# A Mamba, mixture-of-experts and FFN layer: one group's projection work placed anew over four iterations

## Chip, cores and metric

One NeuronCore of a Trainium2 chip runs the whole layer. The metric is the time on the device in microseconds; of the kernel before three runs are known, with 1389.07 us as their median (1388.59 to 1393.22).

## What is computed

The input is x, 4 sequences of 1024 tokens with 256 features. The part that matters here is the Mamba block, which the kernel computes in chunks of 128 tokens:

```python
h = rmsnorm(x, norm_mamba_w)
z, xBC, dt = split(h @ in_proj_w.T)             # 512, 640 and 8 columns
xBC = silu(causal_conv4(xBC) + conv_b)          # 4 taps along the tokens
xs, B, C = split(xBC)                           # 512, 64 and 64
dt = softplus(dt + dt_bias); A = -exp(A_log)
state = state * exp(dt * A) + dt * xs * B       # a scan over the tokens
y = state . C + D * xs
h = rmsnorm(y * silu(z)) @ out_proj_w.T + x     # then gate logits, top 2 of 8 experts
```

After it come the experts (each token's two rows), a layer norm, an FFN with int8 weights and a second layer norm. These two later phases aren't touched by the change.

## The kernel before

**Groups, chunks, iterations.** The Mamba phase has 8 groups of 512 tokens; a group is 4 chunks of 128, and a sequence 2 groups (8 chunks). Each engine runs its own instruction list, written out by hand as a loop over `it`; nothing but semaphores orders the engines among each other. Iteration `it` does the scan of chunk `it` (`within`, `hand_on`, the y of that chunk, `out_proj` of the chunk before, `front` of the chunk after) and the tail of the chunk two before. Into the same four iterations a quarter each of the projections of a later group `g` is placed: `window(it)` (L139) gives `g` and the quarter `w`, 0 to 3. The work "ahead" therefore fills the gaps that the scan's chain leaves, and the order within an engine's list is what decides.

**The scan's chain.** PE: `within` (L623: state products, diagonal products L642, decay products L646), `out_proj` (L683), `front` (L659). VectorE (DVE): `middle` (L867: y_in L874, add L879, y_gated L886), `residual` (L920), `front` (L897: ending with the product of the decay mask and C.B, L912, called the mask product here), `hand_on` (L888). PE's `within` of the next iteration needs that product. ScalarE (ACT): `y_squares`, `b_out` (L440, a copy of B out of a PSUM bank, which waits for the mask product; left out for the last chunk of a sequence), `yt_out`, `h1_squares`, `normalize`. GpSimd (POOL): the powers of -0.5, the decayed state (L316), the indirect DMAs `send` (L333) of the normalized rows to their experts.

**The work ahead, for group g.** `squares` (ACT L374), `norm` (DVE L804: the moment, then GpSimd's power L303, then four multiplies L810), `transposes` (PE L555), `h_parts` (ACT L382 writes the high part, DVE L813 the low part), five `tile`s (PE L574) that ACT carries out (`raw_out` L407), `tap` (ACT L414), `convolve` (DVE L855, three steps L862), `conv_out` (ACT L421, Silu), `dt_proj`, `softplus` on ACT and DVE, which ends in `la` (L842), four `z_tile`s with `z_out`, `sums` (L601), and for each chunk c `spread` (POOL L308: la times a mask, into two buffers), `seg` (PE L612, two halves of 512 columns) and `seg_exp` (ACT L395), whose results are the decays. `route_a` (DVE L944) and `route_b` (L964) choose the experts of group g - 3.

**Where it stands before.** w0: seg of chunk 3 of the group before, transposes, h_parts, tiles 0 and 1. w1: tiles 2 to 4, dt, convolutions 0 and 1. w2: the z tiles, softplus, convolution 2, sends. w3: sums, seg 0 to 2, convolutions 3 and 4 (ahead of `middle` on DVE), squares and norm of the next group (the norm at the end).

**Banks.** Tiles, z tiles, seg and transposes share two PSUM banks, `proj_ps[0]` and `proj_ps[1]`; tile i takes bank `i % 2`, half h of every seg takes bank `1 - h`. The logits' `ranks` use a corner of bank 1. `sums` and dt share bank 3 with y, so they wait for y_gated and `within` in w2 waits for `softplus_in`. Every writer of a bank waits for the reader before it, as in

```python
def seg(g, c):
    q = CH * g + c
    pe.wait_ge(s["lat_ready"], q + 1)
    for h in range(2):
        if c == 0:
            pe.wait_ge(s["z_ready"], CH * g + 3 + h)
        else:
            pe.wait_ge(s["decay_ready"], 2 * q + h - 1)
```

Of the kernel before, what the change touches and what calls it, by code (L numbers as in the profile page):

```python
# [143 lines left out]
def mamba_phase(nc, io, dram, cst, routing):  # L144
    with ExitStack() as ctx:
# [105 lines left out]


# [44 lines left out]
        def _(pool):  # L297
# [46 lines left out]
            for it in range(-6, NQ + 2):  # L344
# [6 lines left out]
                if w == 2:  # L351
                    if 0 <= g - 3:
                        send(g - 3, (0, 1))
                if w == 3:
                    if ahead:
                        spread(g, 0)
                        spread(g, 1)
                    if 0 <= g + 1 < NG:
                        norm(g + 1)
                if w == 0 and 0 <= g - 1 < NG:  # L360
                    spread(g - 1, 3)
                if 0 <= it < NQ:
                    y_norm(it)
                if ahead and w == 3:
                    spread(g, 2)
# [7 lines left out]
        def _(act):  # L373
# [25 lines left out]
            def seg_exp(g, c):  # L399
                q = CH * g + c  # L400
                wait(act, s["intra_done"], q - DECAYS + 1)
                for h in range(2):
                    act.wait_ge(s["seg_done"], 2 * q + h + 1)
                    nc.scalar.activation(flat(decay[:, q % DECAYS, 4 * h:4 * h + 4]), proj_ps[1 - h][:], ACT.Exp)\
                        .then_inc(s["decay_ready"], 1)

            def raw_out(g, i):  # L407
# [3 lines left out]
                nc.scalar.activation(raw[:, g % 2, tile_of(i), TAPS - 1:], proj_ps[i % 2][:], ACT.Identity)\  # L411
# [68 lines left out]
            for it in range(-6, NQ + 2):  # L480
# [44 lines left out]
                if w == 0:  # L525
                    if 0 <= g - 3 < NG - 1:
                        rank_out(g - 3)
                    if ahead:
                        raw_out(g, 0)
                        tap(g, 0)  # L530
                        raw_out(g, 1)
                        tap(g, 1)
                if ahead and w == 1:
                    raw_out(g, 4)
                if ahead and w == 2:
                    z_out(g, 2)
                    z_out(g, 3)
                    tap(g, 4)
                if ahead and w == 3:
                    seg_exp(g, 1)  # L540
                    seg_exp(g, 2)
# [4 lines left out]
        def _(pe):  # L546
# [8 lines left out]
            def transposes(g):  # L555
                pe.wait_ge(s["xn_ready"], CH * (g + 1))
                for k in range(KD):
                    wait(pe, s["decay_ready"], 2 * CH * g - 1 + k)
# [15 lines left out]
            def tile(g, i):  # L574
# [5 lines left out]
                elif i == 1:  # L580
                    wait(pe, s["rank_read"], g - 2)
                else:
                    pe.wait_ge(s["raw_ready"], n - 1)
                col = COL_BC if i == 0 else COL_X + (i - 1) * P
                for k in range(KD):
                    r = split_mm(proj_ps[i % 2][:], w_hi[:, k, col:col + P], w_lo[:, k, col:col + P],
# [28 lines left out]
                for h in range(2):  # L615
                    if c == 0:
                        pe.wait_ge(s["z_ready"], CH * g + 3 + h)
                    else:
                        pe.wait_ge(s["decay_ready"], 2 * q + h - 1)
                    mm(proj_ps[1 - h][:], gt[:], flat(la_t[:, q % LA_T])[:, h * GT:(h + 1) * GT], start=True, stop=True)\  # L620
# [89 lines left out]
            def ranks(g):  # L710

                pe.wait_ge(s["hot_ready"], g + 1)
                pe.wait_ge(s["h_lo_ready"], min(KD * (g + 3) + 1, KD * NG))
                wait(pe, s["decay_ready"], min(2 * CH * (g + 3), 2 * CH * NG))
# [4 lines left out]
            for it in range(-6, NQ + 2):  # L719
# [1023 lines left out]
```

## Time and profile before

| what | us |
|---|---|
| median of three runs | 1389.07 |
| the profiled execution | 1391.1 |
| its span in the profile | 1389.5 |
| prologue, up to the first `within` (L642) | 77.8 |
| Mamba phase, up to about | 600 |
| PE busy in the whole span | 1157.4 (83%) |
| DVE, ACT, POOL busy | 728.5, 642.2, 378.9 |

The profile is one execution; its own time, 1391.1, lies 2.0 above the median of the runs. Times in the rows are microseconds from the start of the span unless marked ns. In a timeline row stand start, duration (from the first start to the last end where several are merged), engine, line, operation, result and operands, count, and in brackets the engine's idle time before it and who ended it. PE's instructions overlap, so its busy time is not a measure of its rate; a matmul that takes twice its usual time ran at half the clock.

### The profile page before, as it was taken

What the parts mean: (1) busy time and instruction counts of PE and PEld (TensorE: products, weight loads), DVE (VectorE), ACT (ScalarE), POOL (GpSimd) and SP (SyncE); (2) the same over time, 40 slices, a digit from 0 to 9 for tenths busy, and PEclk for the clock granted to TensorE, in tenths of its full rate; (3) what the DMA queues carried; (4) which work ended last, traced back from release to release, by engine and by line L of the source; (5) the groups of instructions that cost most, each with busy time, mean ns of one, the idle gap of its engine ahead of it and who ended that gap; (6) DMA issues with size and microseconds to landing.
All of it is one profiled execution on the core that took longest, in us unless ns stands there. A gap on an engine that the chain in (4) does not pass through costs nothing. (4 is left out here: it accounts for less than half of the span.)

```text
span 1389.5 us, 21916 instructions
## 1 busy us (share of the span) xinstructions
PE 1157.4 (83%) x7496; PEld 1017.8 (73%) x7497; DVE 728.5 (52%) x1630; ACT 642.2 (46%) x1292; POOL 378.9 (27%) x328
## 2 busy tenths in 40 slices
PE   1797979797979798802999999999999738887896
PEld 1475858585858586702999999999999726766785
DVE  2666767676767676634333332223333245677754
ACT  1654646364635453201544554554554314454443
POOL 0213234242424242343130321312300044222200
PEclk9899999899989999955999999999999959998898
DMA  2000101010201010127321212212211122121101
GB/s 96 5 4 1 35 1 66 0 66 0 66 1 66 0 50 1 46 84 272 106 98 45 106 45 98 105 45 106 98 45 45 66 93 72 46 73 64 47 16 46
DMA packets 40382, 80.83 MB, mean 58 GB/s; under 512 B 6656, under 2 KB 30080, under 8 KB 39040
## 3 DMA queue, kind: packets, MB, share of 16 engines
q0 software_dynamic: 7440, 35.66, 7.4%
q1 hardware_dynamic: 20640, 32.59, 7.1%
q10 hardware_dynamic: 12240, 11.80, 2.4%
q8 instruction: 33, 0.54, 0.2%
q14 instruction: 29, 0.24, 0.1%
HBM read 48.31 MB, written 30.67 MB: 57 GB/s over the span
## 5 line engine op out<-in xcount | busy, mean ns | idle before, releaser
L1306 DVE TENSOR_TENSOR e_h_lo<-e_bank,e_h_hi 128x512 fp32r<-128x512 f32 x148 | 102.4, 692 | 306.7 <-ACT e_bank L1191 306.7
L1246 PE MATMUL e_bank<-e_x_hi,e_w_hi 128*128 128x256 f32 x592 | 169.6, 287 | 3.2 <-DVE e_x_lo L1291 1.9
L1259 PE MATMUL e_bank<-e_w_hi,e_h_hi 128*128 128x256 f32 x592 | 171.4, 290 | 0.2
L1248 PE MATMUL e_bank<-e_x_hi,e_w_lo 128*128 128x256 f32 x592 | 168.7, 285 | 0.0
L1247 PE MATMUL e_bank<-e_x_lo,e_w_hi 128*128 128x256 f32 x592 | 168.7, 285 | 0.0
L1261 PE MATMUL e_bank<-e_w_hi,e_h_lo 128*128 128x256 f32 x592 | 167.5, 283 | 0.0
L1260 PE MATMUL e_bank<-e_w_lo,e_h_hi 128*128 128x256 f32 x592 | 167.4, 283 | 0.0
L1488 PE MATMUL f_bank<-f_x_hi,ffn_w 128*128 128x512 f32 x256 | 114.9, 449 | 33.4 <-DVE f_x_lo L1584 30.9
L862 DVE SCALAR_TENSOR_TENSOR conv<-raw,conv_w,conv 128x512 f32<-128x512 f32 x120 | 118.4, 992 | 13.1 <-ACT conv L418 9.8
L1246 PEld LDWEIGHTS e_bank<-e_x_hi,e_w_hi 128*128 128x128 f32 x592 | 114.9, 194 | 5.0 <-issue 5.0
L1259 PEld LDWEIGHTS e_bank<-e_w_hi,e_h_hi 128*128 128x128 f32 x592 | 113.5, 192 | 2.2 <-DVE e_h_lo L1306 1.9
L1247 PEld LDWEIGHTS e_bank<-e_x_lo,e_w_hi 128*128 128x128 f32 x592 | 115.0, 194 | 0.0
L1248 PEld LDWEIGHTS e_bank<-e_x_hi,e_w_lo 128*128 128x128 f32 x592 | 114.9, 194 | 0.0
L1260 PEld LDWEIGHTS e_bank<-e_w_lo,e_h_hi 128*128 128x128 f32 x592 | 113.6, 192 | 0.0
L1261 PEld LDWEIGHTS e_bank<-e_w_hi,e_h_lo 128*128 128x128 f32 x592 | 113.5, 192 | 0.0
L1489 PE MATMUL f_bank<-f_x_lo,ffn_w 128*128 128x512 f32 x256 | 111.7, 436 | 0.0
L1189 ACT ACTIVATE e_h_hi<-e_bank 128x512 fp32r<-128x512 f32 x148 | 88.6, 599 | 35.1 <-PE e_bank L1248 24.1
L1128 POOL CAST e_w_hi<-e_stage 128x2048 fp32r<-128x2048 f32 x14 | 29.6, 2117 | 252.6 <-PE e_bank L1261 244.6
L1388 POOL DMA_INDIRECT f_back<-back_rows,back_rows_all x64 | 62.5, 976 | 129.1 <-POOLq L1047 110.6
L1450 ACT ACTIVATE f_gate<-f_bank,f_s_gu 128x512 f32<-128x512 f32 x64 | 44.2, 690 | 114.4 <-PE f_bank L1489 102.2
L1197 ACT ACTIVATE e_y_rows<-e_bank 128x256 f32<-128x256 f32 x74 | 24.4, 381 | 155.9 <-PE e_bank L1261 155.9
L1488 PEld LDWEIGHTS f_bank<-f_x_hi,ffn_w 128*128 128x128 f32 x256 | 55.4, 216 | 49.7 <-DVE f_x_lo L1584 34.4
(223 smaller groups left out, 2828.0 us busy)
## 6 DMA issues: line engine op xcount, KB each, us to landing
e_stage<-in_w POOLq DMA_DIRECT2D x9, 2048.0 KB, 8.6
e_x_rows<-sent_rows SPq DMA_DIRECT2D x38, 256.0 KB, 2.6
back_rows<-e_y_rows ACTq DMA_DIRECT2D x37, 256.0 KB, 2.1
x_in<-in_x SPq DMA_DIRECT2D x8, 512.0 KB, 5.1
x_res_dram<-x_res SPq DMA_DIRECT2D x8, 512.0 KB, 3.2
f_res<-x_res_dram SPq DMA_DIRECT2D x8, 512.0 KB, 3.7
out<-f_out_t SPq DMA_DIRECT2D x8, 512.0 KB, 2.9
sent_rows<-e_zeros SPq DMA_DIRECT2D x8, 256.0 KB, 7.4
```

Of the source, the lines that this page charges most:

```text
L862: r = stt(acc, raw[:, g % 2, k, m:m + GT], conv_w[:, k, m:m + 1], acc, ALU.mult, ALU.add)
L1189: nc.scalar.activation(flat(h_hi[:, 2 * p:2 * p + 2]), h_ps[p][:], ACT.Silu)\
L1246: mm(out, w1h[:, k, t], x_hi[:, k], start=k == 0, stop=False)
L1247: mm(out, w1h[:, k, t], x_lo[:, k], start=False, stop=False)
L1248: r = mm(out, w1l[:, k, t], x_hi[:, k], start=False, stop=k == KD - 1)
L1259: mm(out, h_hi[:, k, t], w2h[:, k], start=k == 0, stop=False)
L1260: mm(out, h_hi[:, k, t], w2l[:, k], start=False, stop=False)
L1261: m = mm(out, h_lo[:, k, t], w2h[:, k], start=False, stop=k == KF - 1)
L1306: tt(flat(h_lo[:, 2 * p:2 * p + 2]), h_ps[p][:], flat(h_hi[:, 2 * p:2 * p + 2]).bitcast(F32), ALU.subtract).then_inc(s["h_lo_ready"], 1)
L1388: nc.gpsimd.indirect_dma_start(out=back[:, g % 2, n // 2, n % 2, :], out_offset=None, in_=dram["back"], in_offset=bass.IndirectOffsetOnAxi ...
L1488: mm(ps[f % 2][:], w_t[:, k, t], x_hi[:, g % 2, k], start=k == 0, stop=False)
L1489: i = mm(ps[f % 2][:], w_t[:, k, t], x_lo[:, g % 2, k], start=False, stop=k == KD - 1)
```

## The change

The norm of group g + 1 is started and ended earlier, so that its transposes and high and low parts lie before the iteration that uses them, and the convolutions lie 1, 2, 1 and 1 in w0 to w3 instead of 0, 2, 1 and 2.

- **ACT.** `squares` of the next group moves from w3 to w2, behind `softplus`. `h_parts` moves from w0 to the end of w3. In w0 `raw_out(0)` and `tap(0)` stand behind `b_out`, then `seg_exp` of chunk 2; after the tail `raw_out(1)`, `seg_exp` of chunk 3, `rank_out`, `tap(1)`. `conv_out` and `tap` follow the convolutions.
- **PE.** `transposes` of the next group move to the end of w3; `seg` of chunk 2 moves from w3 to w0, between tile 0 and `hand_on`; tile 1 and then `seg` of chunk 3 stand behind `y_transposes`, and `ranks` behind them. Banks and waits are chosen anew.
- **DVE.** `moment` is taken out of `norm` and stands in w2 ahead of `middle`; the four multiplies stand in w3 ahead of `middle`; `h_parts` moves to the start of w0; one convolution moves from w3 on: 0 in w0 and 2 in w1 behind `front`, 1 in w1, 3 in w2 and 4 in w3 ahead of `middle`. The halo copy moves to w0.
- **POOL.** The norm's power moves from w3 to w2, ahead of the sends; `spread` of chunk 2 moves from w3 to w0, directly ahead of that of chunk 3.
- All loops start one iteration earlier (-7).

```diff
+        def tile_bank(i):
+            return (1, 0, 0, 1, 0)[i]
+        def seg_bank(c, h):
+            return (1 - h, 1 - h, h, 1 - h)[c]
...
                 if w == 2:
+                    if 0 <= g + 1 < NG:
+                        norm(g + 1)
                     if 0 <= g - 3:
                         send(g - 3, (0, 1))
-                if w == 3:
-                    if ahead:
-                        spread(g, 0)
-                        spread(g, 1)
-                    if 0 <= g + 1 < NG:
-                        norm(g + 1)
+                if ahead and w == 3:
+                    spread(g, 0)
+                    spread(g, 1)
                 if w == 0 and 0 <= g - 1 < NG:
+                    spread(g - 1, 2)
                     spread(g - 1, 3)
                 if 0 <= it < NQ:
                     y_norm(it)
-                if ahead and w == 3:
-                    spread(g, 2)
...
+                if ahead and w == 1:
+                    conv_out(g, 0)
                 if ahead and w == 2:
-                    conv_out(g, 1)
+                    conv_out(g, 2)
                     softplus(g)
-                if w == 3 and 0 <= g + 1 < NG:
+                if w == 2 and 0 <= g + 1 < NG:
                     squares(g + 1)
                 if scan:
                     y_squares(it)
                 if ahead and w == 1:
-                    conv_out(g, 0)
+                    conv_out(g, 1)
                 if ahead and w == 2:
-                    conv_out(g, 2)
-                    tap(g, 3)
+                    conv_out(g, 3)
+                    tap(g, 4)
                 if ahead and w == 3:
-                    conv_out(g, 3)
                     conv_out(g, 4)
...
                 if w == 0:
+                    if ahead:
+                        raw_out(g, 0)
+                        tap(g, 0)
                     if 0 <= g - 1 < NG:
-                        seg_exp(g - 1, 3)
-                    if ahead:
-                        h_parts(g)
+                        seg_exp(g - 1, 2)
...
                 if w == 0:
+                    if ahead:
+                        raw_out(g, 1)
+                    if 0 <= g - 1 < NG:
+                        seg_exp(g - 1, 3)
                     if 0 <= g - 3 < NG - 1:
                         rank_out(g - 3)
                     if ahead:
-                        raw_out(g, 0)
-                        tap(g, 0)
-                        raw_out(g, 1)
                         tap(g, 1)
                 if ahead and w == 1:
                     raw_out(g, 4)
+                    tap(g, 3)
...
-                if ahead and w == 3:
-                    seg_exp(g, 1)
-                    seg_exp(g, 2)
+                if w == 3:
+                    if ahead:
+                        seg_exp(g, 1)
+                    if 0 <= g + 1 < NG:
+                        h_parts(g + 1)
...
                     if c == 0:
                         pe.wait_ge(s["z_ready"], CH * g + 3 + h)
+                    elif c == 1:
+                        pe.wait_ge(s["decay_ready"], 2 * q + h - 1)
+                    elif g + 1 < NG and (c, h) in ((2, 1), (3, 1)):
+                        pe.wait_ge(s["raw_ready"], KC * (g + 1) + c - 1)
+                    elif g + 1 < NG and c == 2:
+                        pe.wait_ge(s["h_lo_ready"], KD * (g + 2))
                     else:
-                        pe.wait_ge(s["decay_ready"], 2 * q + h - 1)
+                        pe.wait_ge(s["decay_ready"], 2 * q - h)
...
                 if w == 0:
+                    if ahead:
+                        tile(g, 0)
                     if 0 <= g - 1 < NG:
-                        seg(g - 1, 3)
-                    if ahead:
-                        transposes(g)
+                        seg(g - 1, 2)
...
                 if w == 0:
+                    if ahead:
+                        tile(g, 1)
+                    if 0 <= g - 1 < NG:
+                        seg(g - 1, 3)
                     if 0 <= g - 3 < NG - 1:
                         ranks(g - 3)
-                    if ahead:
-                        tile(g, 0)
-                        tile(g, 1)
...
-                if ahead and w == 3:
-                    seg(g, 1)
-                    seg(g, 2)
+                if w == 3:
+                    if ahead:
+                        seg(g, 1)
+                    if 0 <= g + 1 < NG:
+                        transposes(g + 1)
...
-                if w == 0 and 0 <= g - 3 < NG - 1:
-                    links[g - 3] = route_a(g - 3)
+                if w == 0:
+                    if ahead:
+                        h_parts(g)
+                    if 0 <= g - 3 < NG - 1:
+                        links[g - 3] = route_a(g - 3)
                 if ahead and w == 1:
-                    if g % 2:
-                        halo(g)
-                    convolve(g, 0)
-                if ahead and w == 2:
-                    softplus_in(g)
-                    convolve(g, 2)
-                if ahead and w == 3:
-                    convolve(g, 3)
-                    convolve(g, 4)
+                    convolve(g, 1)
+                if w == 2:
+                    if ahead:
+                        softplus_in(g)
+                        convolve(g, 3)
+                    if 0 <= g + 1 < NG:
+                        moment(g + 1)
+                if w == 3:
+                    if ahead:
+                        convolve(g, 4)
+                    if 0 <= g + 1 < NG:
+                        norm(g + 1)
                 if scan:
                     middle(it)
...
                 if ahead and w == 0:
-                    h_parts(g)
+                    if g % 2:
+                        halo(g)
+                    convolve(g, 0)
                 if ahead and w == 1:
-                    convolve(g, 1)
+                    convolve(g, 2)
...
-                if w == 3:
-                    if 0 <= g + 1 < NG:
-                        norm(g + 1)
-                    if ahead:
-                        end_weights(g)
+                if ahead and w == 3:
+                    end_weights(g)
```

## Rows read from the trace of the kernel before

**Rows 1.** Windows view: length; busy us of PE, PEld, DVE, ACT, POOL; clock

```profile
378.42:402.04 23.62, 17.92 (x79) 12.19 (x77) 16.83 (x30) 10.71 (x27) 9.90 (x9) 0.86 0.02 6
402.04:420.17 18.13, 15.90 (x87) 12.72 (x86) 10.99 (x30) 7.40 (x17) 3.52 (x5) 0.91 0.00 1
435.46:449.26 13.80, 13.80 (x81) 11.65 (x81) 11.31 (x29) 10.16 (x20) 9.72 (x11) 1.00 0.20 68
449.26:472.15 22.89, 16.87 (x79) 11.72 (x77) 16.23 (x29) 10.71 (x26) 9.91 (x9) 0.85 0.02 6
472.15:487.60 15.45, 13.06 (x79) 10.41 (x78) 9.69 (x26) 6.47 (x16) 2.73 (x3) 1.00 0.01 1
```

**Rows 2.** Waits of PE, 100 to 560 us: total, times, longest

```profile
PE bank L607 <- DVE y_gated L886: 29.4, 7, 4.3
PE bank L560 <- ACT decay L404: 11.7, 6, 2.2
```

**Rows 3.** Timeline of w3, VectorE, then GpSimd: start, us, engine, line

```profile
448.94 7.95 DVE L862 SCALAR_TENSOR_TENSOR conv<-raw,conv_w,conv 128x512 f32<-128x512 f32 x6
458.31 0.69 DVE L886 TENSOR_TENSOR y_gated<-bank,z_act 128x512 f32<-128x512 f32 x1
466.84 2.78 DVE L810 TENSOR_SCALAR x_norm<-x_in,stat 128x256 f32<-128x256 f32 x4 [1.14 <-POOL stat L305]
...
448.48 0.97 POOL L340 DMA_INDIRECT sent_rows<-xm,row_u  x1 [0.30 <-issue]
450.10 0.85 POOL L320 TENSOR_TENSOR state_p<-state,pex 128x256 f32<-128x256 f32 x1
450.90 4.64 POOL L313 TENSOR_TENSOR la_t<-la,le 128x1024 f32<-128x1024 f32 x2
```

**Rows 4.** Source view of two VectorE lines: duration ns min/median/max

```profile
L810 DVE TENSOR_SCALAR x_norm<-x_in,stat x32: 340/349/1980, 26.1 to 469.3; 128x256 f32<-128x256 f32 x32
...
L862 DVE SCALAR_TENSOR_TENSOR conv<-raw,conv_w,conv x120: 739/752/2477, 35.4 to 523.5; 128x512 f32<-128x512 f32 x120
```

**Rows 5.** Timeline of w3, PE: seg 0 and seg 2

```profile
460.85 3.45 PE L620 MATMUL bank<-la_t,gt 128*128 128x512 f32 x4
...
469.26 1.98 PE L620 MATMUL bank<-la_t,gt 128*128 128x512 f32 x4 [1.72 <-POOL la_t L313]
```

**Rows 6.** Timeline of w0, VectorE, then ScalarE, then PE

```profile
471.78 0.36 DVE L948 MAX8 top<-logits 128x8 f32<-128x8 f32 x4
...
472.85 1.53 DVE L953 CAST top_f<-top_i 128x32 f32<-128x32 uint32 x1
...
475.05 0.76 DVE L874 TENSOR_TENSOR y_in<-bank,pex 128x256 f32<-128x256 f32 x2
...
479.43 1.21 DVE L912 TENSOR_TENSOR decay<-decay,bank 128x1024 f32<-128x1024 f32 x1
...
480.67 0.22 ACT L443 ACTIVATE b_tok<-bank 128x64 f32<-128x64 f32 x1 [2.65 <-DVE decay L912]
486.06 0.60 ACT L411 ACTIVATE raw<-bank 128x512 f32<-128x512 f32 x1 [1.33 <-PE bank L553]
...
477.68 1.98 PE L620 MATMUL bank<-la_t,gt 128*128 128x512 f32 x4
481.52 1.07 PE L560 MATMUL bank<-ident,x_norm 128*128 128x128 f32 x8 [1.86 <-ACT decay L404]
```

**Rows 7.** Timeline of w1: a tap on ScalarE, route_b's first step on VectorE

```profile
429.95 0.80 ACT L418 ACTIVATE conv<-raw,conv_b,conv_w 128x512 f32<-128x512 f32 x1
...
431.33 0.77 DVE L967 TENSOR_TENSOR run<-run,rank_in 128x8 f32<-128x8 f32 x4
```

**Rows 8.** ScalarE's logarithm in w2, squares (source view), z tile 2 on PE

```profile
438.30 0.23 ACT L393 ACTIVATE soft<-soft 128x32 f32<-128x32 f32 x1
...
L379 ACT ACTIVATE x_norm<-x_in x32: 398/400/404, 20.3 to 453.6; 128x256 f32<-128x256 f32 x32
...
445.31 0.48 PE L551 MATMUL bank<-w_hi,h_hi 128*128 128x512 f32 x1
```

More of the change, by code:

```diff
@@ L342, in send @@
                             in_=xm[:, g % 2, c, :], in_offset=None).then_inc(s["xm_sent"], 16)
-            for it in range(-6, NQ + 2):
+            for it in range(-7, NQ + 2):
                 g, w = window(it)
@@ L403, in seg_exp @@
                     act.wait_ge(s["seg_done"], 2 * q + h + 1)
-                    nc.scalar.activation(flat(decay[:, q % DECAYS, 4 * h:4 * h + 4]), proj_ps[1 - h][:], ACT.Exp)\
+                    nc.scalar.activation(flat(decay[:, q % DECAYS, 4 * h:4 * h + 4]), proj_ps[seg_bank(c, h)][:], ACT.Exp)\
                         .then_inc(s["decay_ready"], 1)
@@ L410, in raw_out @@
                 wait(act, s["conv_ready"], KC * (g - 1))
-                nc.scalar.activation(raw[:, g % 2, tile_of(i), TAPS - 1:], proj_ps[i % 2][:], ACT.Identity)\
+                nc.scalar.activation(raw[:, g % 2, tile_of(i), TAPS - 1:], proj_ps[tile_bank(i)][:], ACT.Identity)\
                     .then_inc(s["raw_ready"], 1)
@@ L479, in _ @@
             nc.scalar.activation(a_neg[:], a_neg[:], ACT.Exp).then_inc(s["a_exp"], 1)
-            for it in range(-6, NQ + 2):
+            for it in range(-7, NQ + 2):
                 g, w = window(it)
@@ L557, in transposes @@
                 for k in range(KD):
-                    wait(pe, s["decay_ready"], 2 * CH * g - 1 + k)
+                    wait(pe, s["decay_ready"], 2 * CH * (g - 1) + 3 + k)
                     for c in range(CH):
@@ L580, in tile @@
                 elif i == 1:
+                    wait(pe, s["decay_ready"], 2 * CH * g - 3)
+                elif i == 2:
+                    wait(pe, s["decay_ready"], 2 * CH * g)
+                    if g == 0:
+                        pe.wait_ge(s["raw_ready"], n)
+                elif i == 3:
                     wait(pe, s["rank_read"], g - 2)
+                    if g < 3:
+                        wait(pe, s["decay_ready"], 2 * CH * g - 1)
+                    if g == 0:
+                        pe.wait_ge(s["raw_ready"], n - 2)
                 else:
@@ L617, in seg @@
                         pe.wait_ge(s["z_ready"], CH * g + 3 + h)
[L618 to L620 removed]
+                    elif c == 1:
[4 more added lines that the diff above has]
+                        pe.wait_ge(s["h_lo_ready"], KD * (g + 2))
+                    else:
+                        pe.wait_ge(s["decay_ready"], 2 * q - h)
+                    mm(proj_ps[seg_bank(c, h)][:], gt[:], flat(la_t[:, q % LA_T])[:, h * GT:(h + 1) * GT], start=True, stop=True)\
                         .then_inc(s["seg_done"], 1)
@@ L712, in ranks @@
                 pe.wait_ge(s["hot_ready"], g + 1)
-                pe.wait_ge(s["h_lo_ready"], min(KD * (g + 3) + 1, KD * NG))
-                wait(pe, s["decay_ready"], min(2 * CH * (g + 3), 2 * CH * NG))
+                pe.wait_ge(s["decay_ready"], min(2 * CH * (g + 3), 2 * CH * NG))
                 wait(pe, s["rank_read"], g)
@@ L717, in ranks @@
                 mm(rank_ps[:, 32:64], ones[:], flat(hot[:, 2]), start=True, stop=True).then_inc(s["rank_done"], 1)
-            for it in range(-6, NQ + 2):
+            for it in range(-7, NQ + 2):
                 g, w = window(it)
@@ L802, in _, with moment @@
             dve.wait_ge(s["a_ready"], 1)
-            def norm(g):
+            def moment(g):
                 dve.wait_ge(s["ss_ready"], CH * (g + 1))
@@ L807, in norm @@
                     .then_inc(s["ms_ready"], 1)
+            def norm(g):
                 dve.wait_ge(s["rs_ready"], g + 1)
@@ L981, in _ @@
             links = {}
-            for it in range(-6, NQ + 3):
+            for it in range(-7, NQ + 3):
                 g, w = window(it)
```

3 lines of the change are left out of this document (1 added, 2 removed).

## The prediction, made before the change was run

> **What bounds the kernel now.** The whole run has three phases, and only the first, the Mamba phase (about 600 us), is touched. I first cut it into its iterations, each from the first diagonal matmul (L642) of one `within` to the next, and asked the windows view what every engine did in each [rows 1]. The code calls the four iterations of a group w0 to w3 after its own variable, and I do too. Two numbers are to be seen: the length of a stretch and PE's busy time in it. w2 (435.46) is 13.80 us long with PE busy 13.80: PE alone sets it. w3 is 22.89 to 23.62 long with PE busy 16.87 to 17.92, w0 is 15.45 to 18.13 with 13.06 to 15.90. So PE bounds w1 and w2, waits bound w3 and w0, and a group takes some 70 us (402.04 to 472.15).
>
> The waits view names them [rows 2]: 29.4 us in seven waits of 4.3 of the running sums for y_gated (w3), 11.7 us of the transposes for the exponentials (w0). The timeline of w3 shows why [rows 3]: DVE runs two convolutions, 7.95 us, before it reaches the y of that iteration, so y_gated ends at 459.00, 9.74 after the window's start. A convolution step takes 752 ns at the median and up to 2477, a norm multiply 349 and up to 1980 [rows 4]: the long ones are those that meet a GpSimd spread (450.90, two in 4.64 us). One such step is held per spread, for about 1.6 us. After the 4.3 us of idleness PE comes back at half its clock (1.2 instead of 2.4 GHz): seg 0 takes 3.45 us [rows 5], the same four matmuls 1.98 in w0 [rows 6]. The end of w3 is set by GpSimd: the norm's power, then spread 2, for which seg 2 waits 1.72 [rows 5].
>
> **w3, after.** Out: convolution 3, seg 2 with its wait, squares. In: the four norm multiplies ahead of y, transposes of the next group at the end. Convolution 4 (three steps, 2.3 us) begins at -0.3 and ends at 2.0; the multiplies would end at 3.2. But GpSimd's sends now start later in w2 (below) and end at about 1.8 instead of 0.2 [rows 3], so h1's power, the decayed state (0.85 [rows 3]) and spreads 0 and 1 run from 1.8 to 7, across the multiplies. One multiply waits for the decayed state, another for spread 0: norm ends at 5.8, y_gated at 8.0 (y_in to y_gated 2.2), 1.8 earlier than now. PE's idleness falls from 4.3 to 2.5, where the clock may drop or not. From seg 1's end to logits, seg 2 and its wait (3.6 us: 1.98 and 1.72 less overlap) go; transposes (1.07) and their wait for seg 1's second exponential (0.6) come; half the clock loss goes (0.8). Sum: -1.8 - 3.6 - 0.8 + 1.7 = -4.5 for groups 3 and 5. In groups 4 and 6 ACT skips the copy of B (last chunk of a sequence) and need not await the mask product: I take -6. Groups 1 and 2 have no sends, so the spreads fall on the convolution and the norm as now: -3 each. Group 7 has neither norm nor transposes: -6. Together -33; bounds -24 (two multiplies held by both spreads, half clock) to -47 (no multiply held, y_gated at 5.4).
>
> **w0, after.** PE does tile 0 (1.4), then seg 2 in two halves; the second half overwrites the bank of tile 0 and waits for raw_out(0), which ACT issues behind the copy of B, which waits for DVE's mask product of that iteration. DVE now first does h_lo, 1.4 us (it runs from -0.4 to 1.0), then route_a, 2.0 us without a held step (471.78 to 475.05 is 3.27 with the cast held 1.53 [rows 6]). Now two spreads run there, from 0.3 or 0.9 (with a decayed state) to 4.3 or 4.9, and hold the cast and the comparison: y_in begins at 5.0 or 5.6 instead of 2.9 or 3.3. From y_in to the end of the mask product is 5.6 [rows 6]; with B's copy and raw_out 0.8 more (0.22 and 0.60 [rows 6]), PE goes on at 11.4 or 12.0, having stopped at 7.7. The wait is 3.7 to 4.3 us, where today's is 1.86 [rows 6] or 2.2 [rows 2]. Behind it stand seg 2's half, hand_on, both transposes, tile 1 (1.4), seg 3 (1.98 [rows 6], its second half after raw_out(1)), ranks (now straight behind seg 3's exponentials, 0.9) and the logits, in all 6.8 to 8: the window is 18.0 or 20.2, +2.6 or +2.1. The clock is the unknown. After 1.86 of idleness it stayed (1.00 in [rows 1]), with waits up to 2.2 a window had 0.91, after 4.3 the windows shown had 0.85 and 0.86, with matmuls at half speed. 3.7 to 4.3 is nearest to the last, so I charge 2.2 more; the bounds are 0 and 3.4. Group 2 has no route_a and gains or loses nothing; five windows (groups 3 to 7) cost 3 x 4.8 + 2 x 4.3 = +23; the window behind the last group (seg 2 and 3, two held steps) +2.5.
>
> The Trainium skill, page SBUF — State Buffer, section "Who interferes with whom", says that a VectorE instruction with at most one input in SBUF does not contend with GpSimd, while two SBUF inputs or the two-port modes do. The trace agrees where it can (y and mask products read PSUM and never stretch); that h_lo, which reads a bank and h_hi, meets a spread, no run here shows. By the page h_lo costs its 1.4; were it held like a convolution step it would be 1.6 us more per w0, which I keep as part of the upper end.
>
> **w1, after.** Convolution 2 follows the mask product, but its tap ends at 430.75 today [rows 7], 2.3 after the product, since ACT does raw_out 2 and 3 first. DVE waits for it, and the state and route_b (2.1 us from 431.33 [rows 7]) end that much later, 0.3 to 0.6 into w2's start; softplus_in, for which PE's `within` of w2 waits (bank 3), comes 0.8 to 1.0 later. +0.9 in five windows (no route_b before group 3) is +4.5; bounds 0 and 7.
>
> **w2, after.** The moment of the next group stands ahead of y on DVE and waits for four squares (400 ns each [rows 8]) that ACT can start only after softplus's logarithm, at 438.53 [rows 8], 3.1 after the start. They end at 4.8; convolution 3 is done at 2.3. DVE idles 2.5 and the mask product comes at 10.6 instead of 8.2. Behind it on ACT stand B's copy and z_out(0), done at 11.4; z tile 2, which began at 9.85 (445.31 [rows 8]), waits 1.6. In w2 PE has no slack, so this lands whole: six windows (group 7 has no next) +9.6; bounds 0 and 15. GpSimd's norm power now stands ahead of the sends: eight sends of 1.3 and a y power behind 6.2 end at 17.2 of a 15.4 us window, which is the 1.8 used above.
>
> **Edges.** In the prologue convolutions move up, but raw_out(2) waits behind conv_out(1): -1.5, bounds -6 to +3. Experts and FFN are untouched: 0. The diff sets no work aside, and spreads 0 and 1 still stand behind the decayed state: they start no sooner.
>
> **Sum.** -33 + 23 + 2.5 + 4.5 + 9.6 - 1.5 = +5.1. The profiled execution is 1391.1 with a span of 1389.5; the median of the runs is 1389.1, 2.0 lower. The difference goes onto the median: 1394.2, slower by 0.4%. About 0.3% (4.2 us) is what a measurement of this kernel tells from no change.
>
> **The rivals.** *The clock holds in w0*: the wait falls across work on both sides, as after 1.86. For it: 3.7 is below 4.3. Against: no row above 2.2 kept it. Minus 11: 1383, chance 0.20. *The norm slips ahead of GpSimd* (the side of faster or no change): it decides in w3, at the point where the sends end later than 2.5 instead of 1.8; then no multiply is held, y_gated is at 5.4 and PE does not idle, 2 us more in each of four windows: 1386, chance 0.18. Both: 1375, 0.06. *GpSimd earlier instead*: both spreads hold a multiply, y_gated stays near 9.7, w3 keeps its clock drop, 9 us more: 1403, chance 0.16. The forecast as summed has 0.40, and 1387 to 1401 for itself.
>
> **Numbers.** Faster: 0.05 of the forecast's own 0.40, 0.14 of the clock's 0.20, 0.07 of the norm's 0.18, all of the 0.06: 0.32. Same: 0.11 + 0.04 + 0.08 = 0.23. Slower: 0.24 + 0.02 + 0.03 + 0.16 = 0.45. The range goes from the case of both gains to the worse one, 1375 to 1404.
>
> **What would show it.** Right: in w3 y_gated near 8 after the start, one or two norm multiplies of some 1 to 2 us; in w0 a PE wait of about 4 us for raw_out ahead of seg's matmul, and half-speed matmuls behind it; in w2 a DVE wait of 2.5 before the moment and a PE wait for z_act. Wrong: w0 at 18 with full-rate matmuls, w3 below 16, or y_gated in w0 before 6 (the spreads held nothing).

## The result, and the profile after

The changed kernel is slower: 1404.76 us median against 1388.83 of the kernel before beside it, ratio 1.0113, 95% interval 1.0066 to 1.016. The profiled execution took 1404.54 with a span of 1402.9, 13.4 above the span before. Two of the ten executions of e2 below (1705 and 1939 us) and two of the kernel before beside e4, e5, e8 and c1 (2865 and 6225 us) ran far slower and are left out of the medians. I cut the span like [rows 1], from the first diagonal product of one `within` to the next, and added up by place. The group that is "ahead" ends with iteration 26; iterations 27 to 30 only finish the scan, and I call them the end.

| us | before | after | difference | forecast |
|---|---|---|---|---|
| prologue, to the first `within` | 77.83 | 73.37 | -4.5 | -1.5 |
| w0, six (iterations 3 to 23) | 98.42 | 114.26 | +15.8 | +23 |
| w1, seven (0 to 24) | 104.30 | 108.14 | +3.8 | +4.5 |
| w2, seven (1 to 25) | 95.76 | 103.82 | +8.1 | +9.6 |
| w3, seven (2 to 26) | 161.89 | 136.06 | -25.8 | -33 |
| the end (27 to 30) | 43.02 | 58.51 | +15.5 | +2.5 |
| all behind iteration 30 | 808.28 | 808.74 | +0.5 | 0 |

Five of the terms nearly cancel (-2.6), as forecast (+2.6). That is partly luck: w0 and w3 each missed their forecast by 7.2, in opposite directions. The end does not cancel: at iteration 27 the changed kernel is 2.6 us ahead (535.65 against 538.20), at iteration 31 it is 12.9 behind.

The windows view of the changed kernel, for a w3, a w0 and a w2 (to set beside [rows 1]) and for iterations 27 to 30 (length; busy us of PE, PEld, DVE, ACT, POOL; clock; DMA share; GB/s):

```profile
452.63:472.32 19.69, 15.54 (x84) 11.17 (x82) 13.23 (x22) 8.34 (x16) 7.41 (x8) 0.91 0.04 15
472.32:491.51 19.19, 15.57 (x75) 11.02 (x74) 12.24 (x34) 7.14 (x17) 4.58 (x4) 0.91 0.00 1
437.54:452.63 15.09, 14.03 (x81) 11.68 (x81) 10.80 (x30) 11.26 (x27) 9.30 (x11) 1.00 0.15 52
535.65:554.49 18.84, 15.39 (x72) 10.24 (x70) 10.96 (x27) 5.17 (x14) 5.90 (x7) 0.83 0.00 1
554.49:568.07 13.58, 12.00 (x59) 10.43 (x57) 7.24 (x21) 2.44 (x8) 0.92 (x2) 0.73 0.10 39
568.07:581.41 13.34, 11.76 (x59) 10.12 (x57) 7.09 (x21) 2.61 (x8) 6.53 (x8) 0.74 0.12 41
581.41:594.16 12.75, 11.77 (x59) 9.99 (x57) 5.95 (x17) 2.61 (x7) 4.95 (x8) 0.73 0.12 41
```

The same view of the kernel before, iterations 27 to 30:

```profile
538.20:550.11 11.91, 10.61 (x68) 8.40 (x66) 9.20 (x27) 3.70 (x11) 3.51 (x5) 1.00 0.01 1
550.11:560.15 10.04, 8.46 (x60) 7.21 (x58) 7.23 (x21) 2.61 (x8) 1.45 (x3) 1.00 0.13 53
560.15:570.63 10.48, 8.90 (x60) 7.33 (x58) 7.09 (x21) 2.61 (x8) 6.69 (x8) 0.95 0.15 52
570.63:581.22 10.59, 9.61 (x60) 8.36 (x58) 5.95 (x17) 2.61 (x7) 4.83 (x7) 0.88 0.14 50
```

Iterations 28 and 29 hold the same work in both kernels (the same ScalarE and VectorE counts), yet take 13.6 and 13.3 us instead of 10.0 and 10.5: their granted clock is 0.73 and 0.74. The timeline of the end shows where it begins; PE of the changed kernel, then ScalarE:

```profile
547.63 3.19 PE L647 MATMUL bank<-la_t,gt 128*128 128x512 f32 x4 [2.46 <-ACT decay L410]
556.35 3.52 PE L673 MATMUL bank<-x_dt,decay 128*128 128x64 f32 x16
...
546.28 0.22 ACT L449 ACTIVATE b_tok<-bank 128x64 f32<-128x64 f32 x1 [2.65 <-DVE decay L943]
546.40 1.08 ACT L410 ACTIVATE decay<-bank 128x512 f32<-128x512 f32 x2
```

Chunk 3's sums (L647) need the banks of chunk 2's, whose exponentials stand on ScalarE behind the copy of B, which waits for the mask product. With no tile left to do, PE idles 2.46 us, and the sums' second half already runs at half clock, as do the decay products of iteration 28 (3.52 us; 1.90 in iteration 27).

Waits of PE, 100 to 534 us (total, times, longest), which answer to [rows 2]:

```profile
PE bank L628 <- DVE y_gated L917: 22.3, 6, 5.0
PE bank L647 <- ACT raw L417: 16.6, 6, 3.5
...
PE bank L562 <- issue: 3.2, 3, 1.1
...
PE bank L562 <- ACT z_act L439: 1.1, 1, 1.1
```

The sums of la still wait for y_gated, up to 5.0 us; the transposes' wait of before has become one of seg 2 for the evacuated tile. The timeline of a w3, VectorE, GpSimd, PE (answers to [rows 3, 5]):

```profile
452.31 2.33 DVE L893 SCALAR_TENSOR_TENSOR conv<-raw,conv_w,conv 128x512 f32<-128x512 f32 x3
454.55 5.48 DVE L841 TENSOR_SCALAR x_norm<-x_in,stat 128x256 f32<-128x256 f32 x4
...
461.46 0.69 DVE L917 TENSOR_TENSOR y_gated<-bank,z_act 128x512 f32<-128x512 f32 x1
...
455.30 0.60 POOL L328 TENSOR_TENSOR state_p<-state,pex 128x256 f32<-128x256 f32 x1
455.88 3.74 POOL L321 TENSOR_TENSOR la_t<-la,le 128x1024 f32<-128x1024 f32 x2
...
462.30 0.38 PE L628 MATMUL bank<-la,le 128*128 128x32 f32 x2 [4.07 <-DVE y_gated L917]
...
463.46 3.36 PE L647 MATMUL bank<-la_t,gt 128*128 128x512 f32 x4
```

The source view of the multiply (minimum, median, maximum ns), beside [rows 4]:

```profile
L841 DVE TENSOR_SCALAR x_norm<-x_in,stat x32: 340/347/4697, 26.1 to 459.7; 128x256 f32<-128x256 f32 x32
```

One multiply takes 4.70 us. In the window above it lies across GpSimd's decayed state and both spreads, which follow each other without a gap from 455.30 to 459.62, and ends with them. In iterations 14 and 18 it looks the same. In iterations 2 and 6 two multiplies are held instead, one by each spread, as in this source view of the multiply from 160 to 180 us (iteration 6):

```profile
L841 DVE TENSOR_SCALAR x_norm<-x_in,stat x4: 340/1162/1982, 167.5 to 171.6; 128x256 f32<-128x256 f32 x4
```

Either way the last multiply ends behind both spreads, in all six windows that have a norm. Timeline of the following w0, VectorE, ScalarE, PE (answers to [rows 6]):

```profile
471.94 1.40 DVE L847 SCALAR_TENSOR_TENSOR h_lo<-bank,nm_w,h_hi 128x512 fp32r<-128x512 f32 x2
...
474.58 1.93 DVE L987 TENSOR_TENSOR hot<-iota_e,top_f 128x32 f32<-128x32 f32 x2
...
476.85 0.76 DVE L905 TENSOR_TENSOR y_in<-bank,pex 128x256 f32<-128x256 f32 x2
...
482.47 0.22 ACT L449 ACTIVATE b_tok<-bank 128x64 f32<-128x64 f32 x1 [2.65 <-DVE decay L943]
482.59 0.59 ACT L417 ACTIVATE raw<-bank 128x512 f32<-128x512 f32 x1
...
479.32 1.02 PE L647 MATMUL bank<-la_t,gt 128*128 128x512 f32 x2
...
483.24 1.98 PE L647 MATMUL bank<-la_t,gt 128*128 128x512 f32 x2 [2.89 <-ACT raw L417]
```

Seg 2 stops after its first half, until ScalarE, past the copy of B, has evacuated tile 0; its second half then takes 1.98 instead of 1.02 us. In w2 the moment waits and z tile 2 is late (VectorE, PE; answers to [rows 8]):

```profile
442.23 0.17 DVE L835 TENSOR_SCALAR stat<-stat 128x4 f32<-128x4 f32 x1 [2.32 <-ACT x_norm L385]
...
448.69 0.50 PE L562 MATMUL bank<-w_hi,h_hi 128*128 128x512 f32 x1 [1.05 <-issue]
```

### The profile page after: what moved, and what is told of

It reads as the page before. It is cut to its first block and busy times, and to the rows that moved or that the text cites. A ratio compares the mean times of both kernels' runs of the same rounds, so it can differ in the third digit from the quotient of the medians.

```text
span 1402.9 us, 21909 instructions
## 1 busy us (share of the span) xinstructions
PE 1165.8 (83%) x7496; PEld 1019.6 (73%) x7497; DVE 717.1 (51%) x1630; ACT 641.1 (46%) x1292; POOL 369.6 (26%) x328
## 5 line engine op out<-in xcount | busy, mean ns | idle before, releaser
L1342 DVE TENSOR_TENSOR e_h_lo<-e_bank,e_h_hi 128x512 fp32r<-128x512 f32 x148 | 102.4, 692 | 306.6 <-ACT e_bank L1227 306.6
L893 DVE SCALAR_TENSOR_TENSOR conv<-raw,conv_w,conv 128x512 f32<-128x512 f32 x120 | 97.8, 815 | 42.1 <-ACT conv L424 38.8
L647 PE MATMUL bank<-la_t,gt 128*128 128x512 f32 x128 | 78.3, 733 | 21.9 <-ACT raw L417 17.4
L1164 POOL CAST e_w_hi<-e_stage 128x2048 fp32r<-128x2048 f32 x14 | 29.6, 2114 | 252.6 <-PE e_bank L1297 244.5
```

Source lines behind the costliest of these rows:

```text
L647: mm(proj_ps[seg_bank(c, h)][:], gt[:], flat(la_t[:, q % LA_T])[:, h * GT:(h + 1) * GT], start=True, stop=True)\
L893: r = stt(acc, raw[:, g % 2, k, m:m + GT], conv_w[:, k, m:m + 1], acc, ALU.mult, ALU.add)
L1342: tt(flat(h_lo[:, 2 * p:2 * p + 2]), h_ps[p][:], flat(h_hi[:, 2 * p:2 * p + 2]).bitcast(F32), ALU.subtract).then_inc(s["h_lo_ready"], 1)
```

## The experiments

Theory 1: the change's main loop is about neutral, and the loss is the end, where the moved chunk makes PE wait and the clock falls. The rivals: the drop at the end comes wherever it comes, whatever the order there; or VectorE's routing, held by two spreads, makes the end late. A second set (e2, e3, e7, e8) puts the waits of the main loop to the test.

Each run is an edit of the changed kernel unless its text says otherwise. Ratios are against the kernel before on the same chip (its medians are 1387.3 to 1388.8); the ratio column is not the quotient of the medians shown. w0 to w3 are sums as in the table above, from the profiled execution.

| run | median us | ratio, interval | w0 | w2 | w3 | 27 | 28 to 30 |
|---|---|---|---|---|---|---|---|
| before | | | 98.4 | 95.8 | 161.9 | 11.9 | 31.1 |
| changed | 1404.8 | 1.0113, 1.0066 to 1.0160 | 114.3 | 103.8 | 136.1 | 18.8 | 39.7 |
| a2 changed again | 1402.5 | 1.0087, 1.0058 to 1.0117 | 116.0 | 109.1 | 135.7 | 18.6 | 36.6 |
| e1 last group back | 1396.8 | 1.0085, 1.0053 to 1.0117 | 114.4 | 103.5 | 135.7 | 12.9 | 36.1 |
| e5 before, last chunk moved | 1393.0 | 1.0067, 1.0034 to 1.0100 | 95.3 | 95.8 | 158.3 | 15.9 | 36.1 |
| e4 idle filled, 27 to 30 | 1392.8 | 1.0045, 1.0016 to 1.0074 | 115.6 | 110.3 | 135.7 | 16.5 | 30.0 |
| f1 filled, 27 only | 1400.7 | 1.0089, 1.0054 to 1.0123 | 115.7 | 109.4 | 131.7 | 16.5 | 34.4 |
| f2 filled, 28 to 30 only | 1399.5 | 1.0066, 1.0043 to 1.0090 | 116.0 | 109.0 | 135.8 | 18.6 | 33.8 |
| e2 raw ahead of B | 1384.5 | 0.9979, 0.9957 to 1.0001 | 97.2 | 105.5 | 134.1 | 18.7 | 36.5 |
| e3 moment later | 1397.3 | 1.0081, 1.0057 to 1.0105 | 115.8 | 102.4 | 134.9 | 16.2 | 29.5 |
| e7 norm behind y | 1371.8 | 0.9887, 0.9848 to 0.9925 | 115.8 | 103.5 | 103.6 | 18.8 | 39.7 |
| e8 second spread later | 1382.3 | 0.9971, 0.9949 to 0.9992 | 115.6 | 108.7 | 124.0 | 16.3 | 29.6 |
| c1 four edits | 1345.5 | 0.9708, 0.9647 to 0.9770 | 97.2 | 100.5 | 104.8 | 14.7 | 39.4 |
| c2 four edits, end filled | 1340.2 | 0.9650, 0.9615 to 0.9685 | 97.2 | 105.6 | 102.7 | 14.7 | 30.0 |

### The end

e1 puts the last group's chunk 2 back into w3; ScalarE and GpSimd likewise:

```diff
                 if w == 0:
...
-                    if 0 <= g - 1 < NG:
+                    if 0 <= g - 1 < NG - 1:
                         seg(g - 1, 2)
...
                     if ahead:
                         seg(g, 1)
+                    if g == NG - 1:
+                        seg(g, 2)
```

> Only the last group's chunk 2 goes back: its spread, segment sums and exponentials run late in the fourth window (iteration 26) again, as in the kernel before; the other seven groups stay as changed. Theory 1 (the loss is the chunk put into iteration 27, where no projection work covers the wait for its exponentials, and TensorE then stays at half clock): iteration 26 about 2.5 us longer than 14.1, iterations 27 to 30 fall from 58.5 to 43 to 46 us, the 16 decay products of iterations 28 and 29 take 1.9 us instead of 3.5, and the time falls from 1404.8 to 1390 to 1393. Rival 2 (the half clock at the end depends only on where these iterations fall in time): the products stay at 3.5 us, iterations 27 to 30 stay above 52, the time above 1398. Rival 3 (the loss is VectorE's routing held by two spreads instead of one in iteration 27): only about 1.8 us come back, 1403.

Iteration 27 fell by 5.9 us, 26 grew by 2.5, the end came to 49.1 and the time to 1396.8. Some 6 to 8 us came back (against 1402.5 and 1404.8), of the 12 to 15 that theory 1 asked for; by the ratios alone e1 is not told from a2. In the profile iterations 28 and 29 stayed at half clock (13.3 us each), only 30 did not. So the wait is one part and the clock another; rival 3's 1.8 us is too little for iteration 27. e5 makes the same move alone in the kernel before (the mirror of that diff).

> The kernel before, with only the last group's chunk 2 put into iteration 27 as the change does (spread, segment sums, exponentials; chunk 3's sums go behind y's transposes). Theory 1 as amended (the wait for chunk 2's exponentials is worth 4.3 us at full clock, 16.2 against 11.9, and the rest of the 15.5 us is clock): iteration 26 shortens by about 2.6 from 21.6, iteration 27 takes 16.2 us or, at half clock, up to 18.8, iterations 28 to 30 take 30 to 31 us at full clock and 39.7 at half; iterations 27 to 30 from 43 to 46 to 58, time 1389 to 1402 against 1388. If the drop of the clock belongs to this order of work itself, 28 to 30 are at half clock here too and the time is above 1396; if it hangs on what came before, they stay at full clock and the time is 1388 to 1391.

Iteration 27 took 15.9 with a wait of 1.97 us, and 28 and 29 fell to half clock, 13.3 each, where the kernel before has 10.0 and 10.5. The time rose by 0.67%, to 1393.0, where above 1396 was expected with such a drop. The move alone makes the kernel before slower.

e4, f1 and f2 fill PE's idle time with products that nobody reads; a2 is the changed kernel again.

```diff
+            def fill(q):
+                if q == FILL0:
+                    pe.wait_ge(s["xdt_ready"], q + 2)
+                    pe.wait_ge(s["xend_ready"], keeps(q + 2))
+                else:
+                    pe.wait_ge(s["decay_ready"], 2 * NQ)
+                to = x_ps if q == FILL0 else proj_ps[0]
+                for _ in range(3 if q == FILL0 else 2):
+                    mm(to[:], gt[:], flat(la_t[:, 0])[:, 0:GT], start=True, stop=True)
...
                     y_transposes(it)
+                if FILL0 <= it < NQ - 1:
+                    fill(it)
```

FILL0 is 27; f1 fills `it == FILL0` alone, f2 `FILL0 < it < NQ - 1`.

> The changed kernel with TensorE given products that nobody reads in the idle time of the end: three of 128x512 ahead of chunk 3's sums in iteration 27, two in each of iterations 28 to 30 ahead of the gate's products. Theory 1 (the idle time of 2.5 us in iteration 27 and of 1.6 us in each later one brings the clock down there): with it filled the decay products of 28 to 30 take 1.9 us instead of 3.5, iteration 27 takes 16.2 to 17 us instead of 18.8 and 28 to 30 take 10.0 to 10.6 each instead of 13.6, 13.3 and 12.8; time about 11 lower, 1391 to 1396. Rival 2 (the drop follows from what came before iteration 27 or from where it falls in time): still 3.5 us in two iterations or more, time 1403 to 1408, the extra products adding to it.

> The changed kernel as it is, beside the two with filled idle time on the same chip. Theory 1: as before, 1400 to 1408, with iterations 28 to 30 at half clock (39.7 us together). If the place of the drop is chance, as in the runs where it fell into iteration 25 instead, this profile shows it there: iteration 25 at 17 to 18.6 us instead of 13.8 and 28 to 30 at 30 us together.

> The changed kernel with the three unread products in iteration 27 alone. If the 2.5 us of idle time of that iteration brings the clock down (theory 1, part a), iterations 28 to 30 are at full clock (10.0, 10.0, 9.5) and the time is 1391 to 1396 as with all of them filled; if it is the 1.6 us in each of 28 to 30 (part b), they stay at half and the time is 1402 to 1408.

> The changed kernel with the two unread products in each of iterations 28 to 30 and none in 27. By part a the clock is down in 28 and 29 (3.5 us of decay products) and these iterations take 13 to 15 us, time 1401 to 1409; by part b they run at full clock, 10.0 to 10.6 each, time 1391 to 1396.

a2 repeats the result: iteration 27 takes 18.6 us and 28 and 29 are at half clock (13.8 and 13.3), 30 is not (9.4). PE's decay products in iterations 27 to 30, in the timelines of f1, f2 and e4 (L676 is L673 of the changed kernel):

```profile
538.65 1.90 PE L676 MATMUL bank<-x_dt,decay 128*128 128x64 f32 x16
555.12 1.90 PE L676 MATMUL bank<-x_dt,decay 128*128 128x64 f32 x16
566.03 3.51 PE L676 MATMUL bank<-x_dt,decay 128*128 128x64 f32 x16
580.08 1.90 PE L676 MATMUL bank<-x_dt,decay 128*128 128x64 f32 x16
```

```profile
543.21 1.90 PE L676 MATMUL bank<-x_dt,decay 128*128 128x64 f32 x16
562.67 3.51 PE L676 MATMUL bank<-x_dt,decay 128*128 128x64 f32 x16
575.62 1.90 PE L676 MATMUL bank<-x_dt,decay 128*128 128x64 f32 x16
585.66 1.90 PE L676 MATMUL bank<-x_dt,decay 128*128 128x64 f32 x16
```

```profile
543.47 1.90 PE L676 MATMUL bank<-x_dt,decay 128*128 128x64 f32 x16
559.93 1.90 PE L676 MATMUL bank<-x_dt,decay 128*128 128x64 f32 x16
569.97 1.90 PE L676 MATMUL bank<-x_dt,decay 128*128 128x64 f32 x16
580.01 1.90 PE L676 MATMUL bank<-x_dt,decay 128*128 128x64 f32 x16
```

With neither filled, two or three of the three iterations are slow; with 27 filled, the drop comes later, in 29 alone; with 28 to 30 filled, it is over after 28; with all filled there is none, and the median falls by 10 to 12 us where either half alone gains 2 to 5. The ten executions of e4 lie at 1389.7 to 1399.4, the nine of the changed kernel at 1398.2 to 1408.2; those of f1 (1398.8 to 1402.6) and f2 (1394.8 to 1404.5) overlap with the latter, so what either half gains in time is not firm. So neither part a nor part b holds alone: each stretch of idle time can bring the clock down, and both were predicted wrongly as the single one.

A reservation: idle time does not always do it. Nine profiled executions have a wait of 1.85 to 2.46 us in iteration 27 and nothing filled behind it; seven ran 28 and 29 at half clock, two (e3, e8) ran 28 to 30 at full clock. The two with all filled (e4, c2) had no drop there. The kernel before idles for 1.30 us in iteration 27 and for the same 1.58 in 28 and 29 as the changed one, and its clock fell little (0.95 and 0.88 in 29 and 30). e3 and e8 had a drop in iteration 25; that does not spare the end, since c1 had both. e4 had that drop too in its profile, though its code up to there is the changed kernel's. Windows view of iteration 25, the changed kernel and then e4:

```profile
507.74:521.51 13.77, 13.77 (x82) 11.65 (x82) 11.15 (x29) 9.89 (x19) 9.67 (x11) 1.00 0.19 68
```

```profile
509.88:528.48 18.60, 18.60 (x82) 15.75 (x82) 11.32 (x29) 9.88 (x19) 9.55 (x11) 0.73 0.14 50
```

Which window a drop falls into thus differs between executions of the same instructions; what decides it stays open. That e4's median gains what a full-rate end is worth (30.0 against 39.7 and 36.6) without the drop in 25 in most of its runs is read from the times, not from a profile.

### w0: the evacuation behind the copy of B

```diff
+                if ahead and w == 0:
+                    raw_out(g, 0)
+                    tap(g, 0)
                 if 0 <= it + 1 < NQ and (it + 1) % SEQ != SEQ - 1:
                     b_out(it + 1)
```

> In the first window ScalarE evacuates and taps the group's first tile ahead of its copy of B, not behind it. Theory 1 (the second half of chunk 2's segment sums waits only because ScalarE stands at the copy of B until VectorE's mask product is done): TensorE's waits for the raw evacuation (16.6 us, 5 of them seen between 100 and 534 us) fall under 3 us in sum, and each first window of groups 3 to 7 (19.2, 21.2, 17.6, 21.3, 19.2) shortens by 2.5 to 3.5 us; main loop about -15, time 1387 to 1392. Rival: something else is as late (y_gated or the exponentials of chunk 2, whose wait then stands ahead of chunk 3's sums or of the transposes): under 1 us per group, 1400 to 1405.

w0 fell by 17 us, to below the kernel before, and the time by 18 to 20, to 1384.5, better than the 1387 to 1392 expected. The wait for the evacuation is nearly gone (waits of PE, as above):

```profile
PE bank L647 <- ACT decay L410: 3.6, 2, 2.5
PE bank L647 <- ACT raw L417: 1.2, 2, 0.6
```

So the +15.8 of w0 hung on one place in ScalarE's list.

### w2: the moment

```diff
                 if scan:
                     y_moment(it)
+                if w == 2 and 0 <= g + 1 < NG:
+                    moment(g + 1)
```

(The call ahead of `middle` goes, and GpSimd's `norm` goes behind `y_norm`.)

> The next group's norm moment moves on VectorE from ahead of the gate of y to behind y's own moment, still in the third window, and GpSimd's power with it behind y's power. Theory 1 (the changed third window is 1.3 us longer only because VectorE stands at the moment until ScalarE's squares are done): the waits of the moment (11.6 us, 5 seen) go, third windows of groups 1 to 6 fall from about 15.1 to 13.8, time about 8 lower, 1396 to 1398. Rival (the squares themselves, in ScalarE's queue ahead of y's squares, make the window longer): VectorE's gain shows up but the windows stay at 15, 1403 to 1405.

Five of the six windows fell to 13.2 to 13.8, as in the kernel before; group 3's took 17.06 and iteration 25 17.04, both at a clock of 0.80 with PE busy throughout, so the sum hardly moved. The mechanism is shown; the time, 1397.3 against 1404.8 and 1402.5, is in the expected range. But the profiled execution, with its end at full rate, is the fastest of the seven (1390.8), so how much of the median the moment gave is open.

### w3: norm multiplies and spreads

e7 moves `norm(g + 1)` on VectorE from ahead of `middle` to behind `y_moment`; e8 leaves it and moves GpSimd's second spread:

```diff
                 if ahead and w == 3:
                     spread(g, 0)
-                    spread(g, 1)
...
+                if ahead and w == 3:
+                    spread(g, 1)
```

(behind `y_norm`).

> The next group's norm multiplies move on VectorE in the fourth window from ahead of the gate of y to behind y's moment (ahead of the state). Theory 1 (the four multiplies, held for 5.5 us by GpSimd's two spreads, make y_gated and so TensorE's sums of la late): y_gated of the fourth windows ends about 4.5 us after their start instead of 9.5 to 10.5, TensorE's wait ahead of the sums of la falls from 4 to 5 us to at most 1.5 us (then the first spread ends last), and the fourth windows of groups 3 to 6 shorten by 2.5 to 4 us each; time 1388 to 1394. Rival (the multiplies are then late for the transposes at the end of the window, or keep the state waiting): the wait moves to the transposes or to the next iteration's state, at most 1 us gained per group, 1400 to 1405.

> The changed kernel with GpSimd's second spread of the fourth window moved behind y's power, so that the two no longer run back to back; the norm multiplies stay where the change put them. Theory 1 (the first norm multiply is held until GpSimd has done both spreads, 4.7 us): it is held for one spread only, the four multiplies take 3.6 us instead of 5.5, y_gated of the fourth windows ends 1.9 us sooner and these windows shorten by 1.5 to 2 us in groups 1 to 6; the time falls by 8 to 12, 1393 to 1397. Rival (each multiply is held by whichever spread runs, or the second chunk's sums now wait for the late spread): the windows stay within 0.5 us, 1402 to 1406.

e7's w3 fell by 32.5 us and the time by 31 to 33, to 1371.8, where 1388 to 1394 was expected. PE's waits for y_gated are gone from its list, the clock of the window below is 1.00, and no multiply is held (windows view of group 6's w3, then the source view):

```profile
426.21:440.10 13.89, 13.81 (x84) 10.31 (x82) 10.46 (x22) 8.34 (x16) 7.58 (x8) 1.00 0.06 21
...
L841 DVE TENSOR_SCALAR x_norm<-x_in,stat x32: 335/343/353, 26.1 to 436.1; 128x256 f32<-128x256 f32 x32
```

In e8, with one spread behind the decayed state, the longest multiply (L842 here) falls from 4.70 to 2.84 us and the four in group 6 to 3.63 (source view, timeline):

```profile
L842 DVE TENSOR_SCALAR x_norm<-x_in,stat x32: 340/344/2841, 26.0 to 448.5; 128x256 f32<-128x256 f32 x32
...
445.22 3.63 DVE L842 TENSOR_SCALAR x_norm<-x_in,stat 128x256 f32<-128x256 f32 x4
```

In these windows the hold is as long as GpSimd's unbroken run: 0.60 + 1.89 + 1.89 = 4.4 against 0.60 + 1.89 = 2.5. w3 gained 12 us, as expected, but the time 20 to 22, twice the expectation: in its profile the end is at full clock too (45.8 us instead of 58.5), which this edit does not explain.

### Together

c1 joins e2, e3 and e7, and in iteration 27 puts chunk 2's exponentials ahead of the copy of B; c2 adds `fill` (two products each, behind `seg` in 27).

> The changed kernel with the raw evacuation ahead of the copy of B, the moment behind y's, the norm multiplies behind y's moment, and the last group's exponentials of chunk 2 ahead of the copy of B. If the causes are separate, as theory 1 has it: first windows 15.5 to 17, third 13.8, fourth 13.9 to 16.5, iteration 27 about 14 to 15 at full clock; from 1404.8 by about -17 (first), -30 (fourth), -6 (third) and -2 to -12 (end): 1340 to 1352. Rival (what one edit frees, the next wait takes, as GpSimd's spread or the clock): 1353 to 1368.

> The kernel with all four edits (1345.5) and two unread products in each of iterations 27 to 30. If filled idle time keeps the clock at the end, iterations 28 to 30 fall from 39.4 to 30 us and the time to 1334 to 1338; if the clock drops there anyway, 1344 to 1350.

c1 came out as theory 1 has it, c2 2 us above its range with 28 to 30 at 30.0 us as expected. The gains of the single edits nearly add up (e2, e3, e7 and 4 us in iteration 27 make some 58 to 64, c1 has 57 to 59), and c2 beats the kernel before by 3.5%. Its end in the windows view (iterations 27 and 28):

```profile
486.04:500.71 14.67, 14.29 (x76) 9.73 (x74) 10.95 (x27) 4.78 (x13) 5.37 (x6) 1.00 0.00 1
500.71:510.75 10.04, 10.04 (x64) 7.85 (x62) 7.24 (x21) 2.62 (x8) 1.45 (x3) 1.00 0.13 53
```

## Why the prediction was wrong

The direction was right, the size was not: 1394.2 was forecast, 1404.8 measured, just above the range. **The step that failed is "the window behind the last group (seg 2 and 3, two held steps) +2.5".** It measured +12.2 (a2) to +15.5. I priced there what VectorE loses to spreads and did not follow the bank: seg 3 needs seg 2's exponentials, which stand behind the copy of B. At full clock iteration 27 takes 16.2 (e3, e8) against 11.9: 4.3 us, and only 1.8 of it is what I priced (y_in begins at 5.0 instead of 3.3). The other 8 to 11 are the clock, some 2.5 of it in iteration 27 and the rest in 28 to 30, whose work the diff does not touch; I had reckoned with a fallen clock only in w0 and w3. That idle time at the end can bring it down rests on e4, c2, f1 and f2, one profile each, and on e4's times; why it did not in e3 and e8 stays open. Without that term the sum was +2.6; the profile has -2.1 (13.4 less 15.5), and a2's, by its span of 1406.4, +4.7.

Point by point:

- **w3, -33 against -25.8.** "One multiply waits for the decayed state, another for spread 0: norm ends at 5.8, y_gated at 8.0" is false. GpSimd's run ended at 7.0 after the window's start, as forecast, but the multiplies ended behind both spreads and not between them: norm at 7.4, y_gated at 9.5, PE idles 4.07 instead of 2.5, and seg 0 keeps its half clock (3.36). Groups 3 to 6 gained 10.9 us where 21 was forecast, the other three 15 where 12 was. I had one hold for each GpSimd instruction from the rows of before [rows 3, 4], where a multiply is held for at most 1.98 us. In the window shown one multiply is held through the whole run instead; in iterations 2 and 6, and in iteration 18 of a2, two are held for 1.98 each, but by the two spreads. w3 thus came out as in the rival "both spreads hold a multiply" (9 us more, 7.2 measured), without its condition in the window shown, since GpSimd was not earlier there. That the rival's 1403 is near the measured time is luck: most of the miss is the end. e7 and e8 show that the multiplies make y_gated late.
- **w0, +23 against +15.8.** The chain was right to the instruction (spreads, comparison, mask product, copy of B, evacuation, seg's second half; e2). The wait was 2.9 to 3.5, not 3.7 to 4.3, since y_in began at 4.5 or 5.1 instead of 5.0 or 5.6: one comparison was held (1.83), the cast for 0.6 at most. The half clock behind it came in four of the five windows of the profile; iteration 15 kept 1.00 and took 17.55 us, where its like took 19.2. So the rival in which the clock holds came true in one window of five, and the drop cost 1.65 us, not 2.2.
- **w2, +9.6 against +8.1.** Right: 2.32 of waiting against 2.5, z tile 2 late by 1.05 against 1.6; e3 takes the windows back to 13.75.
- **w1, +4.5 against +3.8**, 0.7 to 1.0 in five windows: right in size; its cause was not tried by itself.
- **Prologue, -1.5 against -4.5**, inside its bounds.
- **h_lo.** The Trainium skill, page SBUF — State Buffer, section "Who interferes with whom", says that a VectorE instruction with at most one SBUF input, outside the two-port modes, does not contend with GpSimd. For h_lo the trace agrees: the two take 1.40 us, though a spread runs beside the second from 472.62. The norm multiply, with one SBUF input too, was held; whether it ran in a two-port mode, no run here shows. The upper end that I kept for them was not needed.

The clock also moves the main loop between executions: from the first `within` to iteration 27 the changed code took 462.3 us in one profile and 469.0 in another (a2), the one before 460.4. The part outside the end is therefore known only to about 7 us.

## What to carry to other kernels

When work is moved by a window, follow it through the last group too, where nothing fills the gap that it leaves; a wait of 2.5 us there was followed by half clock, 8 to 11 us in two profiles of the same kernel. Before placing an instruction beside another engine's run, reckon that it may not get through until the whole unbroken run is over: the rows had a hold of 1.98 us for this very instruction, and it grew to 4.70. In an engine's list, a job that others wait for should not stand behind one that waits for the end of a chain: moving one evacuation ahead of one copy was worth 17 us.

## What the runs showed of the hardware

A VectorE multiply of 128x256 with one input and its output in SBUF started 0.23 us ahead of the decayed state (455.07 against 455.30), while GpSimd was still at a short power of 128x1, and was held to the end of that and both spreads, 4.70 us; the spreads took 1.89 each. In iteration 6 of the same execution two multiplies were let through one behind each spread, 1.98 each. The kind of instruction does not decide it: the convolution steps of before, with two SBUF inputs, were let through between two spreads, which took 2.3 each (4.64 for two [rows 3]), but in iteration 10 of a2 one was held for 4.70 us as well. a2's convolution steps (source view):

```profile
L893 DVE SCALAR_TENSOR_TENSOR conv<-raw,conv_w,conv x120: 743/752/4695, 35.3 to 529.7; 128x512 f32<-128x512 f32 x120
```

What decides between the two stays open. And filled idle time, 1.7 to 2.6 us of unread products per iteration, kept the granted clock at 1.00 at the end in e4 and c2.
